# The banded attention's path through DRAM: sixteen heads of a key side by side, strips of 48 keys for 32 rows, k rows kept in four runs, normalization factors computed sooner

## The chip, the cores and the metric

One Trainium2 chip, all 8 cores, one launch. Each core runs the same program on its own 2048 of the 16384 tokens (with 8 tokens of halo on either side) and no core talks to another. The metric is the device time in microseconds of the slowest core; lower is better.

## The reference, cut to what matters

One layer: banded attention with a residual and a layer norm, then a mixture of experts with a shared expert and a second layer norm. The change touches the attention alone.

```python
q = ln(silu(x @ Wq));  k = ln(silu(x @ Wkv[:, :C]));  v = silu(x @ Wkv[:, C:])     # ln over each head of 64
wp = silu(x @ Wwin + bwin)                       # 16 widths, 16 sharpnesses a token
width = sigmoid(wp[:, :H]) * 8 + 0.5;  sharp = sigmoid(wp[:, H:]) * 9.5 + 0.5
scores[l, h, w] = dot(q[l, h], k[l + w - 8, h]) * SCALE            # 17 keys: w = 0..16
attn = softmax(scores - (1 - sigmoid((width - |w - 8|) * sharp)) * 10000)
out[l, h] = sum_w attn[l, h, w] * v[l + w - 8, h]
x = layernorm(x + silu(out @ Wout));  x = layernorm(x + ffn(x))
```

## The kernel before, in words

Attention runs in 27 steps `s` (the loop `for s in range(NS)` that every engine's program has). Token tiles of 112 queries (19 of them, the last of 32) pass through it: tile `i4 = s - 4` has its scores computed, tile `i5 = s - 5` its softmax, tile `i6 = s - 6` its weights applied to v; tile `mo` of 128 tokens has its output projection at 7 steps behind its last query, `mt` its first layer norm at 8. In steps 0 to 19 the q and k projections of a unit of four tiles are made as well, two heads' worth of features at a time (`proj`, `stat_q`, `stat_k`, line 704 and lines 770 to 787). From step 20 the shared expert's matmuls fill the places of the projections (`fill`, lines 907 and 917; three to four of them a step in steps 21 to 24). After step 26 come the rest of the shared expert, the routing, 39 tiles of the experts and the output.

**The band through DRAM.** `scores` (line 803) makes for each query all 128 keys of its tile: 8 heads in each of two halves `w`, two PSUM banks in each half. ScalarE copies them (`scores_out`, line 1745) to the SBUF tiles `sw[0]` and `sw[1]`, head of 8 innermost, so one float is written every 32 bytes. SyncE (SP) stores each half to `sc_dram` (line 527) in full, 112 rows of 4 KB, and reads the diagonal band of 17 keys a query back into `band` (line 560) by a row step of 2056 elements in place of 2048, two runs of 544 bytes a row. The softmax's weights take the reverse way: `prb` goes on the diagonal into `aw_dram` (line 538, runs of 272 bytes), which is zero elsewhere, and comes back in full as `wide` (line 570); TensorE transposes it (`att_turn`, line 826) and multiplies it with v.

**The factors.** The layer norm of k needs a mean and a factor for each key and head. They come from small matmuls over k and its square (`stat_k`: k is the stationary operand, taken with every fourth column, so that row p of the result holds keys 4p to 4p+3), then `unit_stats` (VectorE), `unit_variance` (GpSimd), `unit_rstd` (ScalarE: a table load, logarithm, exponential, a table load) and `unit_table` (GpSimd). SP stores the result `kt`, 116 rows of 512 bytes, to `kt_dram` (line 546) in steps 4, 8, 12, 16 and 20, and reads each tile's rows back as `rkb` (line 513). A tile's `rkb` and `band` are used one step later: `softmax_a` (lines 1264 to 1287) is the first thing on VectorE in a step, and `penalty_b` on GpSimd adds `rkb` too.

**The order on each engine is written out by hand** and every engine runs it in order. On SP a step holds: the two stores of `sw`; the store of `prb` (it waits for `v_sm`, the end of the softmax); in the five factor steps the store of `kt` (waits for `g_kt`); the load of `rkb` (behind `m_kt`, the landing of `kt`); the load of `band` (behind `m_sw`, the landing of the stores); the load of `wide`; the stores and loads of x. Nothing overtakes. On ScalarE: `scores_out(0)`, q, `band_tanh` of the tile in softmax, `scores_out(1)`, q, k, `window_out`, `unit_rstd`, k and so on. On GpSimd: `penalty_a`, `rstd_x`, `high_part` (waits for the normed x), `unit_table`, `penalty_b`. GpSimd's own DMA queue (software, q0) carries loads and casts of weights meanwhile: xT at steps 4, 8 and 12, a cast of 1 MB at each of steps 7 to 16, the shared expert's weights at 17 to 20, casts of the down weights at 20 to 23, expert weights from 23.

## Time and profile before

| | |
|---|---|
| time, median of 3 runs (lowest to highest) | 997.92 us (997.02 to 1020.87) |
| the profiled execution, its time | 992.9 us |
| its span on the slowest core (core 4) | 991.3 us |
| spans of the other cores | 968.1 to 984.5 us |
| mean granted TensorE clock, core 4 | 0.944 |
| attention's steps 4 to 26 | from 64 us to about 600 us |

The rows further down are all from core 4 of this execution. Times in them are microseconds from the start of the span, unless marked ns.

### The profile page before, as it was taken

How to read it: one execution, taken by the hardware profiler on the slowest of the kernel's cores; microseconds unless marked ns; L12 is line 12 of the kernel's file. 1: busy time of each engine (PE TensorE's matmuls, PEld its weight loads, DVE VectorE, ACT ScalarE, POOL GpSimd, SP SyncE). 2: the span in 40 equal slices, each digit the busy share in tenths (PEclk: the TensorE clock that was granted, in tenths of full speed). 3: DMA queues.
4: the chain of work that ended last, by engine and by line, in shares of the span. 5: the costliest groups of instructions: out<-in, count | busy, mean ns of one | idle time of the engine just before them, and what ended most of it. 6: DMA issues, size and time to landing. Idle time of an engine off the chain costs nothing.

```text
span 991.3 us, 19373 instructions; the slowest of 8 cores (968.1 to 991.3 us)
## 1 busy us (share of the span) xinstructions
PE 829.9 (84%) x5799; PEld 457.7 (46%) x5799; DVE 439.2 (44%) x956; ACT 364.7 (37%) x602; POOL 345.3 (35%) x451
## 2 busy tenths in 40 slices
PE   1997996999899889885877988798998989978595
PEld 1664653556556656542334444344444444433242
DVE  2224571667467656645445526322332323321243
ACT  0244443366556455562422231022222222222265
POOL 3012332223322333332211111235665666645233
PEclk9998998799989799997989999999999999999798
DMA  9987688877897657899987999999889878897686
GB/s 132 185 153 154 140 174 156 169 172 162 189 192 197 175 143 188 207 158 195 177 147 139 201 172 225 275 298 249 128 121 175 161 137 127 121 250 89 179 296 239
DMA packets 82717, 177.08 MB, mean 179 GB/s; under 512 B 11576, under 2 KB 26108, under 8 KB 82620
## 3 DMA queue, kind: packets, MB, share of 16 engines
q0 software_dynamic: 39872, 74.98, 50.6%
q1 hardware_dynamic: 42748, 100.86, 34.0%
q8 instruction: 54, 0.88, 0.4%
q14 instruction: 43, 0.35, 0.1%
HBM read 154.22 MB, written 84.77 MB: 241 GB/s over the span
## 4 chain that ended last, share of the span: by engine, by line
PE 40%; DMA 35%; issue 9%; DVE 8%; ACT 5%; POOL 2%; DVEq 1%; SPq 0%; POOLq 0%; ACTq 0%
DMA x1dram<-yh,toks 20%; PE ps L704 8%; PE ps L1146 5%; DMA scdram<-sw 4%; PE ps L727 4%; DMA band<-scdram 4%; PE ps L1051 4%; PE ps L715 4%; PE ps L917 3%; DMA ktdram<-kt 3%; ACT sw L1745 3%; PE ps L907 2%; DMA WQK<-Wk 2%; DMA hsdram<-hsb 2%; PE ps L826 1%
## 5 line engine op out<-in xcount | busy, mean ns | idle before, releaser
L2166 POOL DMA_INDIRECT x1dram<-yh,toks x78 | 122.2, 1566 | 113.1 <-DMA x1dram<-yh,toks 91.6
L704 PE MATMUL ps<-XT,WQK 128*128 128x448 bf16 (+3 forms) x640 | 139.4, 367 | 14.1 <-DMA WQK<-Wk 14.1
L1051 PE MATMUL ps<-wall,xgT 128*128 x624 | 150.1, 384 | 1.0 <-issue 1.0
L1051 PE MATMUL ps<-wall,hTt 128*128 x312 | 78.3, 396 | 29.0 <-DVE yh L1628 23.0
L1628 DVE TENSOR_SCALAR yh<-ps,probs 128x512 f32<-128x512 f32 x39 | 29.3, 750 | 147.6 <-DMA x1dram<-yh,toks 140.0
L704 PEld LDWEIGHTS ps<-XT,WQK 128*128 128x128 bf16 x640 | 62.2, 104 | 65.3 <-issue 24.2
L1051 PEld LDWEIGHTS ps<-wall,xgT 128*128 128x128 bf16 x624 | 59.1, 99 | 58.7 <-issue 4.9
L917 PE MATMUL ps<-XT,SGU 128*128 128x512 bf16 x256 | 65.3, 401 | 21.4 <-DVE lgall L1363 21.2
L1745 ACT COPY sw<-ps 112x512 f32<-112x512 f32 (+1 forms) x76 | 76.9, 1119 | 15.5 <-PE ps L803 15.2
L1884 ACT ACTIVATE yh<-ps,probs 128x512 f32<-128x512 f32 x39 | 26.8, 687 | 150.7 <-PE ps L1051 99.8
L715 PE MATMUL ps<-WV,XT 128*128 128x512 bf16 x304 | 73.6, 388 | 2.8 <-ACT kr L1736 2.8
L2039 POOL TENSOR_SCALAR ust<-ust 128x1 f32<-128x1 f32 x16 | 4.5, 281 | 187.5 <-DVE ust L1342 187.5
L1146 PE MATMUL ps<-SD,hs 128*128 128x512 bf16 x256 | 57.9, 390 | 11.4 <-DVE xs L1648 11.4
L1051 PEld LDWEIGHTS ps<-wall,hTt 128*128 128x128 bf16 x312 | 30.9, 99 | 73.9 <-issue 49.9
L907 PE MATMUL ps<-XT,SGU 128*128 128x512 bf16 x256 | 62.5, 388 | 1.4 <-ACT sil L1794 1.4
L727 PE MATMUL ps<-WO,XT 128*128 128x512 bf16 x256 | 60.1, 379 | 0.0
L1272 DVE TENSOR_TENSOR band<-band,rkb 112x272 f32<-112x272 f32 (+1 forms) x19 | 11.0, 580 | 97.0 <-DMA band<-scdram 96.8
L2148 POOL DMA_INDIRECT xg<-xbdram,toki x39 | 39.4, 1010 | 35.9 <-PE ps L1032 15.3
L917 PEld LDWEIGHTS ps<-XT,SGU 128*128 128x128 bf16 x256 | 25.7, 102 | 55.4 <-issue 28.3
L1618 DVE TENSOR_TENSOR hb<-sg,ps 128x512 bf16<-128x512 f32 x39 | 26.7, 684 | 47.5 <-PE ps L1051 47.4
L1867 ACT ACTIVATE sg<-ps 128x512 f32<-128x512 f32 x39 | 23.3, 596 | 62.9 <-PE ps L1051 62.9
L1736 ACT ACTIVATE vr<-ps 128x512 bf16<-128x512 f32 x38 | 22.7, 596 | 64.2 <-PE ps L715 64.2
(230 smaller groups left out, 1438.0 us busy)
## 6 DMA issues: line engine op xcount, KB each, us to landing
scdram<-sw SPq DMA_DIRECT2D x36, 448.0 KB, 7.0
wall<-wgbdram SPq DMA_DIRECT2D x5, 2048.0 KB
xr<-x SPq DMA_DIRECT2D x16, 512.0 KB, 10.1
x1dram<-xr SPq DMA_DIRECT2D x16, 512.0 KB, 7.2
xs<-x1dram SPq DMA_DIRECT2D x16, 512.0 KB, 5.3
out<-xs SPq DMA_DIRECT2D x16, 512.0 KB, 3.6
wide<-awdram SPq DMA_DIRECT2D x18, 448.0 KB, 5.3
wdbdram<-Wd POOLq DMA_DIRECT2D x6, 1024.0 KB, 20.8
```

The lines of the kernel that those rows point to most:

```text
L704: ins = pe.matmul(pP[use % 2][:, 0:w], WQK[:, at + 128 * k:at + 128 * k + 128], xt(k, col, w), start=k == 0, stop=k == 7)
L715: ins = pe.matmul(pP[use % 2][:], xt(k, TQ * i, 128), WV[:, 1024 * k + 512 * gi:1024 * k + 512 * gi + 512], start=k == 0, stop=k == 7)
L727: ins = pe.matmul(pP[use % 2][:], xt(k, 128 * m, 128), WO[:, 1024 * k + 512 * gi:1024 * k + 512 * gi + 512], start=k == 0, stop=k == 7)
L907: ins = pe.matmul(g[:], SGU[:, at + 128 * c:at + 128 * c + 128], xt(c, 512 * tb, 512), start=c == 0, stop=c == 7)
L917: ins = pe.matmul(u[:], SGU[:, at + 4096 + 128 * c: at + 4096 + 128 * c + 128], xt(c, 512 * tb, 512), start=c == 0, stop=c == 7)
L1051: ins = pe.matmul(out, lhsT, w.bitcast(BF16), start=first, stop=last)
L1146: ins = pe.matmul(b[z][:], hs[:, at:at + 128], SD[:, 1024 * c + 512 * z: 1024 * c + 512 * z + 512], start=c == 0, stop=c == 7)
L1628: v.tensor_scalar(yh[2 * (t % 2) + 1][:], dpair[1][:], probs[:, t:t + 1], None, ALU.mult).then_inc(v_y, 1)
L1745: ins = a.copy(view(sw[w], 4 * h, [[1, 4], [8, 128]], n), view(pS[h], 0, [[128, 4], [1, 128]], n))
L1884: a.activation(yh[2 * (t % 2)][:], dpair[0][:], AF.Copy, scale=probs[:, t:t + 1]).then_inc(a_y, 1)
L2148: q.indirect_dma_start(out=xg[t % 3][:], out_offset=None, in_=xb_dram, in_offset=bass.IndirectOffsetOnAxis(ap=toki[:, t:t + 1], axis=0)).t ...
L2166: q.indirect_dma_start(out=half_rows, out_offset=bass.IndirectOffsetOnAxis(ap=toks[z][:, t:t + 1], axis=0), in_=yh[2 * (t % 2) + z][:], in ...
```

## The change

What it does, part by part:

- **Heads.** The 16 heads of a key lie side by side: `sw` is one tile [128, 2048] with position 16·key + head, and so are `sc_dram`, `band`, `pen`, `prb`, `aw_dram` and `wide`. A band row is one run of 272 elements: 1088 bytes for the scores, 544 for the weights. ScalarE's copy writes one float every 64 elements in its innermost loop. Views with an outer pair of 8 heads lose that dimension.
- **Strips.** The store of `sw`, the load of `wide` and the zeroing of `aw_dram` go in strips: for rows r to r+31 only keys r to r+47, four DMAs a tile (32, 32, 32 and 16 rows; 3072 or 2048 bytes a row for the scores, half of that for the weights). The store waits for both halves.
- **k rows.** A k row of 464 keys is kept in four runs of 116, key 4m+r at 116r+m. ScalarE reads the projection with step 4 out of PSUM and writes it packed; `stat_k` reads its stationary operand packed; `scores` takes its 128 keys as four runs of 32.
- **Biases.** The three one-row matmuls that add a bias (three bf16 parts of a float) become one with three rows, in `window` and in `router`.
- **Factors.** On ScalarE `unit_rstd` goes ahead of `window_out` (in step 20 straight behind `scores_out`), on GpSimd `unit_table` ahead of `high_part`, on SP the store of `kt` ahead of that of `prb`. Loads of weights and x are issued in the same steps as before.

```diff
+def row_groups(n):
+    return [(r, min(32, n - r), 16 * min(48, 128 - r)) for r in range(0, n, 32)]
+def groups_until(i, step=1):
+    return 16 * sum(len(row_groups(nq(j))) for j in range(i, -1, -step))
...
-        onesb = sb("onesb", [1, 128], BF16, low)
+        onesb = sb("onesb", [3, 128], BF16, low)
-        sw = [sb(f"sw{j}", [128, 1024], F32, sa) for j in range(2)]
+        sw = sb("sw", [128, 2048], F32, sa)
...
@@ prog_sync (SP) @@
             for j in range(3):
-                sp.dma_start(out=aw_dram[j], in_=wide[0][:]).then_inc(m_zero, 16)
+                for r, k, cols in row_groups(TQ):
+                    sp.dma_start(out=aw_dram[j][r:r + k, 16 * r:16 * r + cols],
+                                 in_=wide[0][0:k, 0:cols]).then_inc(m_zero, 16)
...
-                    for w in range(2):
-                        if i4 >= 3 and w == 0:
-                            sp.wait_ge(m_g[(i4 - 3) % 2], 16 * ((i4 - 3) // 2 + 1))
-                        sp.wait_ge(a_S, 2 * i4 + w + 1)
-                        sp.dma_start(out=bass.AP(sc_dram[i4 % 3].tensor, 1024 * w,
-                                                 [[2048, n], [1, 1024]]),
-                                     in_=sw[w][0:n, :]).then_inc(m_sw[w], 16)
-                if i5 is not None:
-...
+                    if i4 >= 3:
+                        sp.wait_ge(m_g[(i4 - 3) % 2], 16 * ((i4 - 3) // 2 + 1))
+                    sp.wait_ge(a_S, 2 * i4 + 2)
+                    for r, k, cols in row_groups(n):
+                        sp.dma_start(out=sc_dram[i4 % 3][r:r + k, 16 * r:16 * r + cols],
+                                     in_=sw[r:r + k, 16 * r:16 * r + cols]
+                                     ).then_inc(m_sw, 16)
                 if s and s % 4 == 0 and s <= 20:
...
+                if i5 is not None:
...
+                    sp.wait_ge(v_sm, i5 + 1)
+                    sp.dma_start(out=bass.AP(aw_dram[i5 % 3].tensor, 0,
+                                             [[2064, n], [1, CPT]]),
+                                 in_=prb[i5 % 2][0:n, :]).then_inc(m_sca, 16)
...
-                    sp.wait_ge(m_sw[0], 16 * (i4 + 1))
-                    sp.wait_ge(m_sw[1], 16 * (i4 + 1))
-                    sp.dma_start(out=view(band[i4 % 2], 0,
-                                          [[8 * K17, 2], [1, 8 * K17]], n),
+                    sp.wait_ge(m_sw, groups_until(i4))
+                    sp.dma_start(out=band[i4 % 2][0:n, :],
                                  in_=bass.AP(sc_dram[i4 % 3].tensor, 0,
-                                             [[2056, n], [1024, 2], [1, 8 * K17]])
+                                             [[2064, n], [1, CPT]])
...
-                    sp.dma_start(out=wide[i5 % 2][0:n, :],
-                                 in_=bass.AP(aw_dram[i5 % 3].tensor, 0,
-                                             [[2048, n], [1, 2048]])
-                                 ).then_inc(m_wide[i5 % 2], 16)
+                    for r, k, cols in row_groups(n):
+                        sp.dma_start(out=wide[i5 % 2][r:r + k, 16 * r:16 * r + cols],
+                                     in_=aw_dram[i5 % 3][r:r + k, 16 * r:16 * r + cols]
+                                     ).then_inc(m_wide[i5 % 2], 16)
...
@@ prog_tensor @@
-                for j in range(3):
-                    ins = pe.matmul(pST[0:n, 384:416], onesb[0:1, 0:n],
-                                    bias3[0:1, 64 * j:64 * j + 32],
-                                    start=False, stop=j == 2)
+                ins = pe.matmul(pST[0:n, 384:416], onesb[0:3, 0:n], bias3[0:3, 0:32],
+                                start=False, stop=True)
...
-                              view(kr[u % 2], 464 * c + j, [[4, w]]),
+                              kr[u % 2][:, 464 * c + 116 * j:464 * c + 116 * j + w],
                               selk[:], start=True, stop=True)
-                                    view(s2k[n % 2], j, [[4, w]]),
+                                    s2k[n % 2][:, 116 * j:116 * j + w],
...
-                            kr[u % 2][64 * h:64 * h + 64,
-                                      464 * c + TQ * j:464 * c + TQ * j + 128],
+                            view(kr[u % 2], 464 * c + TQ // 4 * j,
+                                 [[116, 4], [1, 32]], 64, 64 * h),
...
-                                       view(wide[i % 2], 1024 * w + t, [[8, 128]], n),
+                                       view(wide[i % 2], 8 * w + t, [[16, 128]], n),
...
@@ prog_vector: b3, by_head @@
-                return view(t, 0, [[8 * K17, 2], [8, K17], [1, 8]], n)
+                return view(t, 0, [[16, K17], [1, 16]], n)
-                return view(t, 0, [[8 * K17, 2], [1, 8], [8, K17]], n)
+                return view(t, 0, [[1, 16], [16, K17]], n)
...
@@ prog_scalar @@
-                    dst = kr[u % 2][:, 464 * c:464 * c + w]
+                    dst = view(kr[u % 2], 464 * c, [[116, 4], [1, w // 4]])
-                a.activation(dst, src[:, 0:w], AF.Silu).then_inc(a_P, 1)
+                got = view(src, 0, [[1, 4], [4, w // 4]]) if kind == "k" else src[:, 0:w]
+                a.activation(dst, got, AF.Silu).then_inc(a_P, 1)
...
-                    a.wait_ge(m_sw[w], 16 * i)
+                    a.wait_ge(m_sw, groups_until(i - 1))
                 for h in range(2):
-                    ins = a.copy(view(sw[w], 4 * h, [[1, 4], [8, 128]], n),
-                                 view(pS[h], 0, [[128, 4], [1, 128]], n))
+                    ins = a.copy(view(sw, 8 * w + 4 * h, [[1, 4], [16, 4], [64, 32]], n),
+                                 view(pS[h], 0, [[128, 4], [32, 4], [1, 32]], n))
...
                     scores_out(i4, 1)
+                if s == 20:
+                    unit_rstd(4)
                 fill(s, 1)
...
                 fill(s, 2)
+                if s and s % 4 == 0 and pj:
+                    unit_rstd(s // 4 - 1)
                 if s < NAT:
                     window_out(s)
-                if s and s % 4 == 0 and projecting(s - 1):
-                    unit_rstd(s // 4 - 1)
...
@@ prog_gpsimd @@
                     rstd_x(mt)
-                    high_part(mt)
                 if s and s % 4 == 0 and projecting(s - 1):
                     unit_table(s // 4 - 1)
+                if mt is not None:
+                    high_part(mt)
```

## Rows read from the trace of the kernel before

**Rows 1.** The page's first part: engine, busy us, share of the span, instructions.

```profile
PE 829.9 (84%) x5799; PEld 457.7 (46%) x5799; DVE 439.2 (44%) x956; ACT 364.7 (37%) x602; POOL 345.3 (35%) x451
```

**Rows 2.** Engines' busy time by stretch: length, busy us (instructions), granted clock, DMA share, GB/s.

```profile
159.30:198.40 39.10, 27.66 (x195) 15.70 (x194) 17.93 (x33) 12.37 (x21) 10.09 (x16) 0.74 0.79 167
198.40:219.90 21.50, 20.78 (x194) 13.22 (x192) 15.23 (x30) 12.25 (x21) 6.78 (x10) 1.00 0.65 160
263.70:292.90 29.20, 24.51 (x194) 13.93 (x192) 18.08 (x35) 12.20 (x21) 10.61 (x16) 0.88 0.84 194
441.00:545.00 104.00, 75.13 (x521) 37.38 (x519) 50.24 (x103) 30.36 (x47) 20.12 (x31) 0.90 0.87 159
570.00:592.00 22.00, 20.25 (x123) 9.84 (x122) 6.64 (x13) 7.15 (x12) 4.51 (x7) 1.00 1.01 159
```

**Rows 3.** The chain that ended last, one undisturbed step: start us, us, what.

```profile
198.98 2.03 ACT sw L1745 x2
...
207.33 0.25 PE ps L740 x3
...
209.77 0.05 PE ps L770
...
212.26 0.11 PE ps L786
```

**Rows 4.** TensorE in order of time: start, us, instructions [idle before, what ended it].

```profile
172.55 0.94 PE L826 MATMUL ps<-sb_ident,wide 112*128 112x112 bf16 x8 [8.45 <-DMA wide<-awdram]
...
201.14 0.43 PE L803 MATMUL ps<-kr,qr 64*112 64x128 bf16 x8 [0.72 <-ACT sw L1745]
```

**Rows 5.** The chain that ended last, steps 7 to 9.

```profile
125.79 9.82 DMA scdram<-sw
...
151.78 11.61 DMA ktdram<-kt
...
163.92 6.90 DMA band<-scdram
```

**Rows 6.** ScalarE in order of time, step 8.

```profile
144.52 0.54 ACT L1736 ACTIVATE kr<-ps 128x464 bf16<-128x464 f32 x1
...
148.61 1.28 ACT L1677 ACT_TABLE_LOAD   x1
```

**Rows 7.** GpSimd in order of time, step 12.

```profile
252.50 0.57 POOL L2040 TENSOR_TENSOR ust<-ust,sb_gb 128x1 f32<-128x1 f32 x1
255.30 1.04 POOL L1989 CAST xhi<-xr 128x1024 bf16<-128x1024 f32 x1 [2.23 <-DVE xr L1349]
256.30 1.69 POOL L2016 TENSOR_TENSOR kt<-stc,kt 116x32 f32<-116x32 f32 x2
```

**Rows 8.** The chain that ended last, steps 12 and 13.

```profile
258.07 3.99 DMA ktdram<-kt
...
262.58 5.61 DMA band<-scdram
```

**Rows 9.** The chain that ended last, steps 20 to 22.

```profile
436.34 10.48 DMA ktdram<-kt
...
447.34 5.17 DMA band<-scdram
...
458.75 13.37 DMA scdram<-sw
...
489.87 15.96 DMA scdram<-sw
```

**Rows 10.** Groups by line and shape on ScalarE: count, busy us, mean ns, idle before.

```profile
L1745 ACT COPY sw<-ps 112x512 f32<-112x512 f32 x72 | 72.9, 1119 | 11.2 <-PE ps L803 10.9
...
L1736 ACT ACTIVATE wbuf<-ps 128x512 f32<-128x512 f32 x32 | 19.1, 597 | 29.8 <-PE ps L727 29.8
...
L1736 ACT ACTIVATE kr<-ps 128x464 bf16<-128x464 f32 x25 | 13.9, 556 | 20.9 <-PE ps L704 20.5
```

**Rows 11.** SP in order of time, step 12: the store of `prb`.

```profile
253.87 0.32 SPq L538 DMA_DIRECT2D awdram<-prb  x1
```

More of the change, by code:

```diff
@@ L877, in router @@
                               wr2[:, 16 * c:16 * c + 8], start=False, stop=False)
-                for j in range(3):
-                    ins = pe.matmul(pA[:, 0:8], onesb[:],
-                                    bias3[0:1, 64 * j + 32:64 * j + 40],
-                                    start=False, stop=j == 2)
+                ins = pe.matmul(pA[:, 0:8], onesb[:], bias3[0:3, 32:40],
+                                start=False, stop=True)
                 ins.then_inc(p_A, 1)
```

82 lines of the change are left out of this document (43 added, 39 removed).

## The prediction

> **What bounds the kernel now.** The first view is the page's first part [rows 1]: TensorE is busy 84% of the span, every other engine under half. So there are two things to ask: what TensorE waits for, and what it does that could be shorter. The second view is the table by stretch, cut at the starts of the steps [rows 2]. The reader is to compare an undisturbed step (198.4 to 219.9, 21.5 us long, 20.78 busy, clock 1.00) with the disturbed ones. Steps 10, 11, 14 and 15 are of the first kind and TensorE sets their pace. Step 9 takes 39.1 us and step 13 takes 29.2, both for the same work, an excess of 17.6 and 7.7; steps 21 to 23 take 104 us with 75.1 busy. They come right behind a step with a store of the factors `kt`. The third view, the chain that ended last, says why: in step 9 it runs through the landing of `kt` (11.61 us) and of `rkb` and `band` (6.90) [rows 5], in step 13 through 3.99 and 5.61 [rows 8], in steps 20 to 22 through `kt` (10.48) and then twice through the store of the scores (13.37, 15.96) [rows 9]. The fourth view, TensorE in order of time, shows where that ends: 8.45 us idle for `wide`, which is queued on SP behind `rkb` and `band` [rows 4]; and while it idles its clock falls to 0.74 of full speed on average of the step [rows 2], so the busy part grows too, 27.66 us for what takes 20.78.
>
> So three kinds of terms: work that TensorE saves in steps it bounds, stalls behind the factor chain, and stalls behind the stores.
>
> **Packed k rows.** In an undisturbed step a statistics matmul over k advances the chain by 0.11 us, one over q by 0.05 [rows 3]. They have 116 and 112 columns to load; what differs is that k's are taken with step 4. Packed they should take 0.05. 16 such matmuls a step save 16 x 0.06 = 1.0; I take 0.9. It counts fully in the 12 steps 4 to 15, half in steps 0 to 3 (there the second chunk of eight waits for its square anyway), and about 0.2 in steps 16 to 19, whose rows have 68 columns: 10.8 + 1.8 + 0.8, less 0.9 for step 8, in front of a stall: 12.5 us. Bounds 0 (step 4 isn't the reason) and 15.
>
> **Biases.** Three matmuls advance the chain by 0.25 us [rows 3], one by a third. That is 0.17 x 19 for the window; the router's three have one of the same kind, at most 0.17 x 16. Where TensorE sets the pace that leaves about 4 us, between 2 and 6.
>
> **Factors sooner.** On ScalarE the first table load stood at 148.61, behind `window_out`; it can now start when the k copy of 144.52 is done, at 145.1 [rows 6]: 3.5 us sooner. In step 12 the rows of GpSimd show the other half: `unit_table` ran at 256.30 behind `high_part` at 255.30, which had waited for the normed x; `rstd_x` was done at 253.07 [rows 7]. With the table's own 1 to 1.7 us `kt` is stored at about 254.6 in place of 258.07 [rows 8], 3.5 sooner. The landing of `kt` I leave as it is: its rows stay 116 of 512 bytes, and 58 KB that take 11.61 us here and 3.99 there [rows 5, 8] are not slow for their bytes. The load of `rkb` and `band` (6.90 and 5.61) has half the runs for `band` (112 in place of 224, beside 112 of `rkb`), so about a third less: 2 us. Together `band` arrives 5.5 us sooner.
> The Trainium skill, "DMA: Bandwidth & Descriptors", in its section on why a DMA increments its semaphore by 16, says that a transfer issued from SP is spread over the largest number of engines up to 16 that divides its outer sizes: 4 for 116 rows, 16 for 112 or 32. By that rule four engines carry 29 rows of `kt` each, between whatever the software queue has on them, and lighter strips on SP's own queue do little for it; without it one might take 4 us off each landing, some 8 us more in the sum.
> - Step 9: the 8.45 us that TensorE waits fall to about 3, and half of the 6.9 us that the low clock cost (27.66 less 20.78) goes: 9 us.
> - Step 13: `band` landed at 268.19, 4.5 us into the step; it would land 1 us ahead of it. All of the 7.7 goes but some: 7 us.
> - Steps 5, 8 and 17 have smaller stalls of the same kinds (in step 7 the load of `band` waited 9.82 us for the second store [rows 5]): 5 us for the three.
> What is late next there is `v_sm`: the load of `band` is queued on SP behind the store that waits for it (253.87 [rows 11]), and it ends with the step's own work.
> Against it: `window_out` now stands behind two table loads and four activations, about 3.5 us. `stat_q` of the second chunk waits for it, some 2 us later than it runs now; `stat_k` and v are queued behind. I take 0.8 us for each of steps 4, 8, 12 and 16: 3 us, between 0 and 8. Putting the store of `prb` behind that of `kt` delays it in step 12 from 253.87 [rows 11] to about 254.9; `wide` is needed a step later, so that costs nothing.
>
> **Strips.** Stores of a tile fall from 2 x 448 KB to 320 KB, loads of `wide` from 448 to 160. In steps 21 and 22 the last store takes 13.37 and 15.96 us to land [rows 9] and `band` waits for it. The strips hold a third of the bytes and half the rows; but they queue behind the same x and hidden stores, so I take 5 us off each, and then `v_sm` becomes the wait. The chain of steps 20 to 23: `kt` 3.3 sooner, `band` 1.7, a store 5, `band` 2, a store 5: 17 us of the 104. Bounds: 5 (only the factors) and 33 (all of it but the 71 us that TensorE needs). Four issues in place of one at 0.32 us each [rows 11] make the last strip 1 us later than a single DMA, on the path in few steps: 1 us in all.
>
> **The copies of ScalarE.** A score copy with one float every 32 bytes takes 1119 ns, a packed float output of the same length 597 [rows 10]. The new one writes every 256 bytes; no row has that step. TensorE waits for the first pair in each step: 2.03 us of copies [rows 3], 0.72 us idle [rows 4]. I take 1119, the nearest row. Bounds: 597 takes the whole idle time, 0.72 x 19 = 14 us gained; double, 2240, makes every pair 2.2 us longer. The k copy (556 ns [rows 10]) now reads PSUM with step 4: between 556 and, by the ratio of the score copy, 1040. It has slack of 2 us and more, but in steps 0 to 3 the last statistics wait for it: 1 us, between 0 and 3. The transposes take their stationary rows every 32 bytes in place of 16; VectorE's sums and maxima every 64 in place of 32: nothing, bounded by 0.06 us (what step 4 costs a load) x 16 x 19 = 18 us against, and by 2 us for.
>
> **Given back.** Behind attention the DMA engines are full (share 1.01 at 570 to 592 [rows 2]) with expert weights whose issue is tied to the steps and so moves along. 4 us of the 17 from steps 21 to 23 are squeezed back.
>
> **Sum**, against the profiled execution: 12.5 + 4 + 9 + 7 + 5 - 3 + 17 - 1 - 1 - 4 = 45.5 us. 992.9 (1.6 of it outside the span) becomes 947.4. The median of the runs is 5 above that execution, so 952; I say 950, as the slowest core is the one with the longest stalls (the others end at 968 to 985) and has most to gain.
>
> **Rivals.**
> 1. *The factor chain stays late, or the end gives it back.* `kt` is 116 rows in little packets beside casts and weight loads; stored sooner, it meets more of them and lands when it did. Or the weight loads behind attention, already at share 1.01, can't be moved. For: 11.61 and 10.48 us for 58 KB in steps with weight loads, 3.99 in step 12 [rows 5, 8, 9]. Against: step 12 loads xT too. Of the 38 us of the stall terms about 14 remain: 992.9 - 45.5 + 24 = 971, so 975 as a median.
> 2. *The wide write step is cheap.* The Trainium skill, "Vector Engine (DVE) Microarchitecture Reference", in its section on stream behaviour, measured that single words at a small step of 24 words cost 2.5 ns a column and at large hops 1.7; that is for VectorE. As a mechanism here: if the copy shortens to 860 ns (halfway between 1119 and 597 [rows 10]), the pair takes 0.5 us less and the idle 0.72 becomes 0.2, 19 times: 10 us, and the chain in steps 21 and 22 gains 1 more; 940.
> 3. *The write step is dear, and it ends slower.* If a copy takes 2240 ns or more, each pair is 2.2 us longer. The first pair stops TensorE, the second delays q's copy, whose product it needs 1.4 us later: 2.2 + 1.5 us in each of 19 steps is 70 us, against a gain of 45: 1020. It decides from about 1800 ns. Against: no strided form in the trace costs more than twice its packed one.
> 4. *The strided PSUM read or the transposes' loads are what counts*: up to 18 + 3 us of cost, 970.
>
> **How the numbers follow.** Forecast (940 to 960): 0.50. Rival 1: 0.22. Rival 2, with larger gains in steps 21 to 23 (915 to 940): 0.15. Rival 4: 0.08. Rival 3: 0.05. The range from 922 to 976 leaves out rival 3, a part of rival 1 and the low end of rival 2. A measurement of this kernel tells some 2% from no change: 978 and 1018. Under 978: the forecast, rival 2, most of rivals 1 and 4, 0.88; within 2%: 0.08; slower: 0.04.
>
> **What would show it.** In the profile after: the L786 pieces at 0.05 us; steps like 198 to 220 at about 20.5 us; the store of `kt` in step 8 at 11 us after the step's start in place of 14.7, and step 9 under 31 us, step 13 under 23; the stores of scores in steps 21 and 22 landing in 11 us or less and the three steps in about 87; ScalarE's score copy near 1119 ns and the idle time before the second scores at 0.7. The prediction is wrong if that copy's mean has moved by hundreds of ns, if the landing of `kt` grows as much as its issue moved, or if steps 4, 8, 12 and 16 grow by more than 2 us.

## The result and the profile after

The changed kernel takes 963.85 us (median of 4 runs, 962.99 to 964.63), 0.966 of the kernel before [0.9639, 0.9686]. In a second group of runs it took 954.87, a ratio of 0.9631 [0.9559, 0.9703]. So 34 to 37 us are gained, where 48 were forecast. Executions in which one die ran at a lower clock than the other are left out of every time and ratio from here on; the profile of `casts_late` is of such an execution (1044.87 us), and its rows are from core 4, whose span (995.9 us) and clock (0.930) are like those of its undisturbed executions.

The slowest core is now core 7 (span 961.6), the others end at 948.6 to 959.1. Before they ended at 968.1 to 991.3. The median core gains 20.3 us (977.2 to 956.9), the slowest 29.7: a third of the 29.7 is that core 4 no longer stands 14 us behind the median.

The page's first part, as in [rows 1], now of core 7; TensorE is busy 18 us less and its share is the same:

```profile
PE 811.5 (84%) x5729; PEld 437.0 (45%) x5729; DVE 442.0 (46%) x961; ACT 361.2 (38%) x602; POOL 343.7 (36%) x451
```

Core 4 by stretch, to be held against [rows 2]: step 9, step 10, step 13, and step 21 up to the last transposes of `wide` (the same work took 103.4 us before).

```profile
157.00:186.40 29.40, 22.72 (x189) 13.47 (x190) 18.19 (x34) 12.19 (x21) 11.48 (x16) 0.88 0.70 161
186.40:207.00 20.60, 19.82 (x189) 12.27 (x190) 14.74 (x30) 12.09 (x20) 6.65 (x10) 1.00 0.58 140
249.00:274.40 25.40, 21.91 (x187) 12.67 (x189) 18.39 (x35) 11.97 (x21) 10.49 (x16) 0.93 0.76 196
418.00:508.90 90.90, 73.71 (x489) 36.85 (x495) 49.12 (x102) 29.93 (x47) 20.17 (x31) 0.92 0.83 154
```

The undisturbed step went from 21.5 to 20.6 us. On this core step 9 went from 39.1 to 29.4, step 13 from 29.2 to 25.4. But core 4 was the worst core before. Here is the length of each step, from the first `scores` matmul of one to that of the next, as the median of the eight cores. `after_again` is a second profile of the changed kernel, called the repeat below; the rows under it are those of the experiments.

```
step               4    5    6    7    8    9   10   11   12   13   14   15   16   17   18   19   20   21
before          15.6 22.8 16.6 16.6 22.0 31.3 21.6 21.6 22.3 29.1 21.5 21.0 21.4 22.9 19.2 19.6 21.9 30.4
after           17.9 18.0 15.7 15.7 20.4 31.6 20.6 20.6 21.9 21.1 20.6 20.0 21.8 19.1 18.9 18.9 23.6 25.1
after_again     17.6 17.2 15.7 15.7 20.4 30.9 20.6 20.6 21.9 21.1 20.6 20.0 21.7 19.2 18.9 18.9 23.6 25.3
k_step4         18.3 16.2 16.4 16.4 21.1 31.0 21.3 21.3 22.6 21.9 21.3 20.8 22.3 19.4 19.0 18.9 24.2 25.3
no_strips       17.9 20.2 15.7 15.7 20.7 32.2 20.6 20.6 21.9 25.8 20.6 20.0 22.2 21.4 18.9 18.9 24.2 25.3
act_order_und.  15.6 21.0 15.7 15.7 20.7 31.1 20.6 20.6 21.7 21.8 20.6 20.0 19.9 21.3 18.9 18.9 20.2 26.4
orders_undone   15.6 21.2 15.7 15.7 20.7 31.6 20.6 20.6 21.7 22.2 20.6 20.0 20.4 20.1 18.9 18.9 20.3 25.4
three_undone    15.4 22.9 16.4 16.4 21.1 30.7 21.3 21.3 22.0 25.5 21.3 20.8 20.1 23.9 19.0 18.9 20.2 32.6
casts_early     17.6 17.3 15.7 15.7 20.4 31.1 20.6 20.6 21.9 21.6 20.6 27.8 24.8 19.6 18.9 25.1 25.8 25.1
quiet8          17.9 17.6 15.7 16.1 20.4 20.6 20.6 30.6 28.5 21.6 20.6 20.0 22.1 19.1 19.5 18.9 24.3 25.3
spread8         17.9 18.1 15.7 15.7 20.4 20.6 20.6 20.6 21.9 24.5 20.6 20.1 21.5 19.2 19.3 18.9 23.6 25.3
```

Two things stand out in the first three lines: step 9 has hardly moved on the median core (31.3 to 31.6 and 30.9), and steps 4 and 20 have grown by 2.3 and 1.7 us. From the last scores (the second half of step 22's) to the last transposes of `wide` it took 56.6 us before and 55.4 after: little gained there either. Counted from the first scores of step 22 the stretch is 67.6 us before, 65.6 after and 66.1 in the repeat.

The chain of core 4, start and length; in it the landings that answer to [rows 5, 8, 9]:

```profile
147.18 10.95 DMA ktdram<-kt
...
158.61 2.97 DMA band<-scdram
...
239.57 5.19 DMA ktdram<-kt
...
245.24 5.43 DMA band<-scdram
...
435.89 9.02 DMA band<-scdram
...
454.89 14.47 DMA scdram<-sw
...
469.43 3.38 DMA band<-scdram
```

`kt` of step 8 still takes 10.95 us (11.61 before), and the last store of scores 14.47 (15.96 before), though that is the landing of a single strip: the last tile has 32 queries, so its scores are one transfer of 32 rows and 96 KB, where before they were two of 128 KB. `kt` of step 20 has left the chain.

`kt` of step 8 lands when the cast beside it does. On core 4 the cast of `Wu` was issued at 141.28 and took 16.7 us, until 158.0; `kt`, stored at 147.18, landed at 158.13. The issue on GpSimd, and its line among the DMA issues (count, KB, us to landing):

```profile
141.28 0.78 POOL L2061 DMA_DIRECT2D wgbdram<-Wu  x1
...
wgbdram<-Wu POOLq DMA_DIRECT2D x1, 1024.0 KB, 16.7
```

The other cores and step 12 show the same: where the cast is still under way when `kt` is stored, `kt` lands with it or at most some 2 us ahead of it. As medians of the eight cores, in us from the start of the step:

```
                  kt stored   kt landed   cast landed
before, step 8         14.2        24.9          25.1
after,  step 8         10.9        21.7          22.4
before, step 12        16.1        19.1          19.3
after,  step 12        12.2        17.3          17.5
before, step 16        14.4        16.4          12.5
after,  step 16        11.4        13.4          10.8
```

In step 16 the cast is over before `kt` is stored, and `kt` takes 2.0 us.

TensorE of core 4 in step 9, with its idle time in brackets, and two rows of VectorE:

```profile
162.84 0.69 PE L836 MATMUL ps<-sb_ident,wide 112*128 112x112 bf16 x8 [1.51 <-DMA wide<-awdram]
...
169.70 0.94 PE L836 MATMUL ps<-sb_ident,wide 112*128 112x112 bf16 x8 [4.41 <-DVE att L1257]
```

```profile
161.80 0.68 DVE L1285 TENSOR_TENSOR band<-band,rkb 112x272 f32<-112x272 f32 x1 [12.32 <-DMA band<-scdram]
...
169.00 0.56 DVE L1257 COPY att<-ps 128x896 bf16<-128x896 bf16 x1
```

The 8.45 us for `wide` [rows 4] have become 1.51, but behind them TensorE waits 4.41 for VectorE's copy of `att`, which stands in VectorE's queue behind the first softmax steps, and these wait for `band` (161.58). The granted clock of the step is 0.88 (0.74 before) and its busy time 22.72 for what takes 19.82 in step 10.

ScalarE and GpSimd did what the change says [rows 6, 7]: the first table load starts at 144.00, right behind the k copy, and `unit_table` runs ahead of `high_part`:

```profile
143.37 0.56 ACT L1750 ACTIVATE kr<-ps 128x464 bf16<-128x464 f32 x1 [0.71 <-PE ps L716]
144.00 1.28 ACT L1690 ACT_TABLE_LOAD   x1
...
147.95 0.20 ACT L1768 ACTIVATE wps<-ps 112x32 f32<-112x32 f32 x1 [0.18 <-issue]
```

```profile
238.96 0.52 POOL L2032 TENSOR_TENSOR kt<-stc,kt 116x32 f32<-116x32 f32 x2
241.29 1.04 POOL L2005 CAST xhi<-xr 128x1024 bf16<-128x1024 f32 x1 [1.81 <-DVE xr L1362]
```

Its price is TensorE's wait for `window_out` in step 4, 2.31 us, where 0.8 were forecast:

```profile
75.78 0.18 PE L780 MATMUL ps<-selq,sq 128*112 128x4 bf16 x1 [2.31 <-ACT wps L1768]
```

And the groups of core 4 by shape, from 60 to 540 us (count, busy us, mean ns, idle before), beside [rows 10]:

```profile
L1759 ACT COPY sw<-ps 112x512 f32<-112x512 f32 x72 | 69.4, 1070 | 8.9 <-PE ps L813 8.6
...
L836 PEld LDWEIGHTS ps<-sb_ident,wide 112*128 112x128 bf16 x288 | 23.4, 155 | 19.6 <-issue 16.5
...
L1750 ACT ACTIVATE kr<-ps 128x464 bf16<-128x464 f32 x26 | 14.4, 554 | 23.4 <-PE ps L716 23.4
...
L793 PEld LDWEIGHTS ps<-selk,kr 128*116 128x116 bf16 x104 | 12.7, 136 | 3.6 <-issue 0.9
```

The score copy takes 1070 ns with a step of 256 bytes (1119 with 32), the k copy 554 though it reads PSUM with step 4 (556), the transposes' loads of `wide` 155 with a step of 32 bytes. TensorE idles 0.64 us before the second scores of a step (0.72 [rows 4]).

### The profile page after: what moved, and what is told of

Same layout as the page of the kernel before. It is cut to its first block, busy times and chain, and to the rows that moved or that the text cites. A ratio compares the mean times of both kernels' runs of the same rounds, so it can differ in the third digit from the quotient of the medians.

```text
span 961.6 us, 19304 instructions; the slowest of 8 cores (948.6 to 961.6 us)
## 1 busy us (share of the span) xinstructions
PE 811.5 (84%) x5729; PEld 437.0 (45%) x5729; DVE 442.0 (46%) x961; ACT 361.2 (38%) x602; POOL 343.7 (36%) x451
## 4 chain that ended last, share of the span: by engine, by line
PE 40%; DMA 34%; issue 10%; DVE 7%; ACT 5%; POOL 3%; DVEq 0%; SPq 0%; ACTq 0%; POOLq 0%
DMA x1dram<-yh,toks 22%; PE ps L716 8%; PE ps L1154 5%; PE ps L727 5%; PE ps L739 4%; DMA scdram<-sw 3%; PE ps L925 3%; ACT sw L1759 3%; PE ps L915 2%; DMA ktdram<-kt 2%; DMA band<-scdram 2%; PE ps L1059 2%; DMA WQK<-Wk 2%; DMA hsdram<-hsb 2%; PE ps L836 1%
## 5 line engine op out<-in xcount | busy, mean ns | idle before, releaser
L716 PE MATMUL ps<-XT,WQK 128*128 128x448 bf16 (+3 forms) x640 | 132.9, 354 | 13.6 <-DMA WQK<-Wk 13.6
L1641 DVE TENSOR_SCALAR yh<-ps,probs 128x512 f32<-128x512 f32 x39 | 29.3, 751 | 155.8 <-DMA x1dram<-yh,toks 144.1
L1900 ACT ACTIVATE yh<-ps,probs 128x512 f32<-128x512 f32 x39 | 26.8, 687 | 162.8 <-PE ps L1059 87.8
L716 PEld LDWEIGHTS ps<-XT,WQK 128*128 128x128 bf16 x640 | 60.1, 101 | 60.7 <-issue 18.2
L1759 ACT COPY sw<-ps 112x512 f32<-112x512 f32 (+1 forms) x76 | 73.3, 1070 | 13.6 <-PE ps L813 12.4
L1808 ACT ACTIVATE sil<-ps 128x512 f32<-128x512 f32 x32 | 19.0, 597 | 73.5 <-PE ps L915 73.5
L1385 DVE TENSOR_TENSOR hsb<-sil,ps 128x512 bf16<-128x512 f32 x32 | 21.8, 685 | 52.5 <-PE ps L925 39.5
```

Of the source, the lines that this page charges most:

```text
L716: ins = pe.matmul(pP[use % 2][:, 0:w], WQK[:, at + 128 * k:at + 128 * k + 128], xt(k, col, w), start=k == 0, stop=k == 7)
L1641: v.tensor_scalar(yh[2 * (t % 2) + 1][:], dpair[1][:], probs[:, t:t + 1], None, ALU.mult).then_inc(v_y, 1)
L1759: ins = a.copy(view(sw, 8 * w + 4 * h, [[1, 4], [16, 4], [64, 32]], n), view(pS[h], 0, [[128, 4], [32, 4], [1, 32]], n))
L1900: a.activation(yh[2 * (t % 2)][:], dpair[0][:], AF.Copy, scale=probs[:, t:t + 1]).then_inc(a_y, 1)
```

## The experiments

All times are medians; a ratio is to the kernel before on the same chip, and times of different groups of runs are compared by their ratios only. Theory A: what is left in steps 9 and 22 to 24 is the traffic of the software queue (the casts of weights), beside which every transfer of the band's path lands late. Theory B: it is the transfers' own shape or their own queue. The first four runs undo or add one part.

**k rows with step 4.** The k row in one run again: the copy out of PSUM, `stat_k`'s operands and the keys of `scores` as before. With it the score copy writes one float every 64 bytes in place of every 256. All else is as changed.

```diff
-                              kr[u % 2][:, 464 * c + 116 * j:464 * c + 116 * j + w],
+                              view(kr[u % 2], 464 * c + j, [[4, w]]),
...
-                    dst = view(kr[u % 2], 464 * c, [[116, 4], [1, w // 4]])
+                    dst = kr[u % 2][:, 464 * c:464 * c + w]
...
-                    ins = a.copy(view(sw, 8 * w + 4 * h, [[1, 4], [16, 4], [64, 32]], n),
+                    ins = a.copy(view(sw, 8 * w + 4 * h, [[1, 4], [16, 128]], n),
```

> The changed kernel with the k rows kept in one run again: stat_k takes its stationary operand with step 4, ScalarE copies k from packed PSUM, scores reads 128 adjacent keys, and the score copy writes every 64 bytes in place of every 256. First theory (the packed stationary operand is worth 0.9 us in each step that TensorE bounds): undisturbed steps go from 20.6 to 21.5 us, the whole from 963.9 to about 976. Rival (the shorter step comes from the biases or from other work, and the gap between 0.11 and 0.05 us lies in the 116 columns): steps stay at 20.6, time within 2 us of 963.9. The score copy, 1070 ns now and 1119 with 32 bytes: if the step of the write sets it, it moves with 64 bytes.

966.42 us, ratio 0.9725 [0.9669, 0.9782]. The loads of `stat_k` are back at 199 ns, and TensorE-bound steps take 21.3 in place of 20.6:

```profile
L793 PEld LDWEIGHTS ps<-selk,kr 128*116 128x116 bf16 x104 | 20.7, 199 | 3.2 <-issue 0.5
```

Over steps 4 to 21 the medians add up to 7 us more (377.8 against 371.6 and, in the repeat, 369.9), and the stretch ahead of step 4 to 1.5: the packed rows are worth 8.5 us, not 12.5. Steps whose end something else sets (5, 9, 13, 18 and on) give nothing for them.

**The store of `kt` in two pieces**, 112 rows and 4.

```diff
-  sp.dma_start(out=bass.AP(kt_dram[u].tensor, 0, [[128, 116], [1, 128]]), in_=kt[u % 2][0:116, :])
+  for r, k in ((0, 112), (112, 4)):
+      sp.dma_start(out=bass.AP(kt_dram[u].tensor, 128 * r, [[128, k], [1, 128]]), in_=kt[u % 2][r:r + k, :])
```

> The changed kernel with the store of kt in two parts, 112 rows and 4 rows, in place of 116 rows. First theory (a transfer of 116 rows runs on four DMA engines, 29 rows each, one behind every packet of the software queue): in step 8 the landing falls from 10.95 us to 4 or less, step 9 from about 29 to 33 us to 23 to 25, the whole by 5 to 8 us, to about 957. Rival (kt waits for what SP queued ahead of it, or for the software queue as a whole): landing stays at 9 to 11 us, the time at 964.

957.81 us, ratio 0.9636 [0.9579, 0.9694]: no difference. `kt` of step 8 landed after 7.8 us on the median core in place of 10.7, and step 9 stayed at 31.9. The chain of core 4 shows where it went:

```profile
143.79 5.99 DMA ktdram<-kt
...
150.25 9.13 DMA band<-scdram
```

5.99 and 9.13 in place of 10.95 and 2.97. `kt` no longer landed with the cast (18.8 us into the step, the cast at 23.8, on the median core), yet `band` landed 5.8 us into step 9, where it was 5.7. The Trainium skill, "DMA: Bandwidth & Descriptors", section "Why a DMA increments its semaphore by 16 and not by 1", has a transfer spread over the largest number up to 16 that divides its outer sizes. The landing agrees (10.95 to 5.99), the step's length does not depend on it.

**ScalarE's order undone.** `unit_rstd` behind `window_out` again, and in step 20 at its old place.

```diff
-                if s == 20:
-                    unit_rstd(4)
...
-                if s and s % 4 == 0 and pj:
-                    unit_rstd(s // 4 - 1)
                 if s < NAT:
                     window_out(s)
+                if s and s % 4 == 0 and projecting(s - 1):
+                    unit_rstd(s // 4 - 1)
```

> The changed kernel with unit_rstd back behind window_out on ScalarE (and back at its old place in step 20); the orders on GpSimd and SP stay changed. First theory (window_out behind two table loads costs TensorE 2.3 us in step 4 and 0.5 to 1.8 in steps 8, 12 and 16, and the sooner kt gives back more in step 9 only): steps 4, 8, 12 and 16 shrink by 6 us together, step 9 grows by 3, 5 by 1; the whole is 2 us faster, about 962. Rival (the ScalarE order is what made kt early): steps 5, 9, 13 and 17 grow by 3 us or more each, the whole is 970 or more.

958.57 us, ratio 0.9647 [0.9579, 0.9715]: no difference. Steps 4, 16 and 20 are 2.3, 1.9 and 3.4 us shorter than with the move, the steps behind them 3.0, 2.2 and 1.3 longer. Over steps 4 to 21 the medians add up to 370.6 us, with the move to 371.5 and 369.7. The move only shifts time from a step to the one before it.

**No strips.** `row_groups` returns one group of full rows.

```diff
-    return [(r, min(32, n - r), 16 * min(48, 128 - r)) for r in range(0, n, 32)]
+    return [(0, n, 2048)]
```

> The changed kernel with the store of the scores, the load of wide and the zeroing of aw each one transfer over all rows and all 2048 columns again (896 and 448 KB a tile in place of 320 and 160). First theory (bytes matter little, as the landing of the scores in the last steps is set by what is queued ahead on SP, 14.5 us for a last strip of 32 KB): steps 21 to 23 longer by 3 to 6 us, step 9 by 1 to 3, the whole 970. Rival (the strips carry the gain of the last steps): steps 21 to 23 go back to 104 us, step 9 grows by 5 us or more, the whole 985 or more.

972.97 us, ratio 0.98 [0.9748, 0.9852]. Some 15 us slower than kt_split and act_order_undone on the same chip: in steps 5, 13 and 17 (2.2, 4.7 and 2.3 us), not in 21, and 3.5 us behind the first scores of step 22. What the strips did for step 13 shows in the landing of `kt`. In step 12 it takes 7.6 us on the median core without them and 5.1 with them (4.4 in the repeat), and again it lands with the cast, here 20.2 us into the step, the cast at 20.4. Core 4:

```profile
239.93 7.10 DMA ktdram<-kt
```

The second group repeats the changed kernel beside three others.

> The changed kernel itself, as the control of this group: the absolute times of two groups of runs differ by some 1% (the kernel before took 997 us in one and 991 in another), so single edits are to be read against this one. Expected: 0.966 of the kernel before (958 where that takes 991). The expert loop, which was 283.5 us long in the first profile and 278 to 282 in four variants of it: if the growth of 7 us belongs to the change it is over 281 again, if it is scatter it may be anything from 277 to 284.

954.87 us. The expert loop is 278.2 us long (283.5 in the first profile, 276.7 before). The two profiles of the changed kernel differ by 5 us there, so no growth of the loop is shown.

**All three moves undone**, on GpSimd and SP too.

```diff
@@ GpSimd @@
                     rstd_x(mt)
+                    high_part(mt)
                 if s and s % 4 == 0 and projecting(s - 1):
                     unit_table(s // 4 - 1)
-                if mt is not None:
-                    high_part(mt)
@@ SP: the store of kt back behind the store of prb @@
```

> All three moves put back: on ScalarE the two table loads and roots of the factors stand behind the window's product, on GpSimd the factor table behind the high part of x, on SP the store of the probabilities ahead of the store of kt; packed k, strips and joined biases stay. Theory 1 (the moves are what makes steps 9 and 13 short): the store of kt in step 12 is issued 16 us into the step in place of 12, steps 9 and 13 grow by 3 and 4 us, some 6 to 10 us slower than the changed kernel in all. Theory 2 (its landing ends with other traffic whenever it is issued, and the shorter step 13 comes from half the runs of band): within 3 us of the changed kernel.

958.9 and 960.2 us in two runs, against 952.8 to 958.0 for the repeat of the changed kernel: too few to tell apart. Step 9 is the same (31.6), step 13 grows by 1.1. `kt` of step 12 is issued 16.5 us into the step in place of 12.2, but it lands sooner:

```profile
240.42 1.92 DMA ktdram<-kt
```

1.92 us on core 4 where it took 5.19. On the median core it lands after 2.0 us where the repeat takes 4.4: of the 4.3 us that the store comes sooner some 2 arrive. Over steps 4 to 21 the medians add up to 370.2 us, the same as with the three moves. Theory 2 is nearer, though what it says of the runs of `band` was not tested by itself.

**The x and hidden transfers behind the scores** in steps 20 and 21.

`tail(s)` holds the stores of x1 and `xb`, the load of x and the stores of the hidden rows. For these two steps it is called behind the next step's stores of `sw`, and so ahead of the load of `band`.

```diff
+                if s - 1 in (20, 21):
+                    tail(s - 1)
...
+                if s not in (20, 21):
+                    tail(s)
```

> In steps 20 and 21 the stores of x1 and of its high part, the load of x and the stores of the hidden rows are issued behind the next step's stores of scores, so these find SP's queue empty. Theory 1 (a store of scores, even one third of the bytes, lands late because of what SP's queue still carries): the last strip of step 21 lands in under 6 us in place of 14.5, steps 21 to 23 lose 8 to 15 us and the time 5 to 10. Theory 2 (the 16 engines are full of expert weights of the software queue and each queue gets its share whatever is ahead): it lands in 10 us or more still, and the time stays within 2 us. Theory 3 (TensorE is bound there by VectorE's work on the router): the strip lands early, steps 22 and 23 stay as they are.

955.65 us, ratio 0.9635 [0.9561, 0.971]: no difference. On core 4 the last store lands in 8.13 us in place of 14.58 (the repeat), and `band` takes 10.92 in place of 4.03:

```profile
435.92 8.13 DMA scdram<-sw
...
444.11 10.92 DMA band<-scdram
```

So a part of the store's landing did come from SP's own queue (7.8 us on the median core in place of 14.8), and `band`, which now has the same x and hidden transfers ahead of it, pays it back.

**The six down casts late**, all in step 24.

```diff
-                for n in {20: (0,), 21: (1, 2), 22: (3, 4), 23: (5,)}.get(s, ()):
+                for n in {24: (0, 1, 2, 3, 4, 5)}.get(s, ()):
```

> The six loads with a cast of the expert's down weights that the software queue gets in steps 20 to 23 are all issued in step 24. Theory 1 (SP's own queue makes the scores late): their landing stays at 9 to 15 us. Theory 2 (the casts fill the engines): landings of the scores and of kt in steps 20 to 23 fall to 3 to 6 us, steps 21 to 23 lose 8 us or more; but the weights then arrive later and the head of the expert loop grows by up to as much, so the time is between 8 us less and 5 us more.

1002.85 us, ratio 1.0122 [1.0048, 1.0197]: the expert loop starts at 650.7 in place of 593.5. But the stretch from the last scores to the last transposes is 49.8 us long in place of 56.4, and from the first scores of step 22 it is 52.9 in place of 66.1. The issues of DMAs between 380 and 500 us of core 4 (count, KB each, median us to landing), first of the repeated changed kernel, then of this one:

```profile
scdram<-sw SPq DMA_DIRECT2D x7, 96.0 KB, 6.9
...
awdram<-prb SPq DMA_DIRECT2D x3, 59.5 KB, 6.9
```

```profile
scdram<-sw SPq DMA_DIRECT2D x7, 96.0 KB, 1.9
...
awdram<-prb SPq DMA_DIRECT2D x4, 59.5 KB, 1.6
```

The same strips through the same queue, with the x and hidden transfers where they were, land in 1.9 us when the casts are gone. The last store takes 1.8 us on every core, where the median of the repeat is 14.8. Theory A holds there, and a cast is not to be put off. Can it be put earlier?

**The down casts early.**

```diff
-                for n in {20: (0,), 21: (1, 2), 22: (3, 4), 23: (5,)}.get(s, ()):
+                for n in {14: (0,), 15: (1,), 18: (2,), 19: (3,), 23: (4, 5)}.get(s, ()):
```

> Holding back the six loads with a cast of the expert's down weights made steps 21 and 22 to 24 shorter by some 12 us together, and the expert loop start 57 us later. Here they are spread over steps with a free share of the DMA engines: 14, 15, 18, 19, and the last two in step 23, behind the last load of scores. Theory 1 (those casts, running beside the stores of scores and kt of steps 20 to 22, are what the strips ran into): the last stores land in 3 to 8 us, from the last scores to the last transpose of wide 50 us in place of 57, the loop starts on time, 943 to 950 where the changed kernel takes 957 (ratio 0.950 to 0.957). Theory 2 (the traffic only moves, and costs in steps 14 to 19 what it gives in 20 to 22): 0.962 to 0.968.

967.85 us, ratio 0.9693 [0.9626, 0.976]: no better. Last scores to last transposes took 48.9 us, 7 less, but steps 15, 16, 19 and 20 grew by 7.8, 3.0, 6.2 and 2.2: what the casts saved behind step 20 they cost in the steps to which they went, and mostly one step later, in the step that uses what was loaded beside them.

**Steps 8 and 9 without software traffic.** Their two casts in steps 10 and 11, the load of xT in 10.

```diff
-                if s in (4, 8, 12):
-                    load_xT(s // 4 + 1)
+                if s in (4, 10, 12):
+                    load_xT({4: 2, 10: 3, 12: 4}[s])
-                if 7 <= s < 17:
-                    precast(s - 7)
+                for n in {7: (0,), 10: (1, 2), 11: (3, 4), 12: (5,), 13: (6,),
+                          14: (7,), 15: (8,), 16: (9,)}.get(s, ()):
+                    precast(n)
```

> Step 9 is 28 to 33 us long in every variant, for work that takes 20.6. In steps 8 and 9 the software queue gets nothing here: their two casts of gate and up weights go to steps 10 and 11, the load of xT to step 10. Theory 1 (the same as in steps 21 and 22: casts beside them make kt, rkb, band and wide late): kt lands in under 5 us in place of 8 to 11, step 9 is 21 to 24 us long, 6 to 9 us less in all. Theory 2 (what is left of step 9 is VectorE's row of work and ScalarE's extra step, and the low clock behind it): kt lands early, step 9 stays above 27, under 3 us less in all.

970.36 us, ratio 0.9708 [0.9652, 0.9764], and the clearest answer of the series: `kt` lands in 2.0 us on every core and step 9 takes 20.6 us on every core. Core 4 in steps 9 to 12:

```profile
155.70:176.30 20.60, 19.78 (x189) 12.23 (x190) 14.81 (x28) 12.27 (x21) 6.83 (x11) 1.00 0.34 86
176.30:197.20 20.90, 19.78 (x187) 12.21 (x188) 12.33 (x25) 12.02 (x21) 5.42 (x6) 1.00 1.01 154
197.20:229.80 32.60, 21.84 (x187) 12.81 (x189) 15.78 (x32) 12.05 (x21) 7.49 (x11) 0.84 0.98 165
229.80:256.10 26.30, 23.11 (x187) 13.68 (x189) 14.82 (x30) 15.45 (x28) 10.04 (x19) 0.87 0.84 155
```

The last column but one is the DMA engines' share. It is 0.34 in step 9, which waits for nothing. Step 10, with two casts and xT, has 1.01 and loses nothing; step 11, which uses what was loaded beside them, is 12 us longer. VectorE's order and ScalarE's table loads were all still there in step 9, and it ran like any other step, at a clock of 1.00.

**Three parts undone:** packed k, strips and moves (the edits above together). Left are the joined biases and the one band layout.

> Packed k rows, strips and the three moves all undone; left of the change are the one band layout (16 heads of a key side by side, 112 runs of band, the score copy that writes every 64 bytes), and the joined biases. Singly they cost 9 to 10, 15 and about 3 us when undone. If their effects add up and the layout with the biases is worth the 4 to 6 us that are then left: 985 to 989 where before takes 992 (ratio 0.991 to 0.997). If the strips and the moves overlap (they shorten the same chain), it is faster than the sum says: 978 to 983 (ratio 0.985 to 0.990).

992.47 us, ratio 0.9942 [0.9876, 1.0008]. Taken singly from 0.9631 the k rows are worth 0.009, the strips 0.017, the moves some 0.004 (from their two runs): 0.030 in all, and together 0.031. Each ratio is known to some 0.006, and within that they add up. Step 21 is the exception: 32.6 us with all three undone, 25.3 to 26.4 with any single one undone. Why any two of them are enough there was not looked at.

**Quarters of casts**, the version that the others point to: the two casts of steps 8 and 9 in pieces of 32 rows (`precast_quarter(n, k)` casts rows 32k to 32k+31), xT back in step 8.

```diff
+                if 7 <= s < 17 and s not in (8, 9):
+                    precast(s - 7)
+                for n, k in {10: ((1, 0),), 11: ((1, 1),), 13: ((1, 2),), 14: ((1, 3), (2, 0)),
+                             15: ((2, 1), (2, 2)), 18: ((2, 3),)}.get(s, ()):
+                    precast_quarter(n, k)
```

> With the software queue silent in steps 8 and 9 step 9 took 20.6 us on all cores in place of 28 to 33, but two whole casts (1 MB each as written) in each of steps 10 and 11, and xT in step 10, cost 8 to 10 us in each of two steps out of 11 to 13. Here xT stays in step 8, and the two casts of steps 8 and 9 are cut into quarters of 256 KB: one each in steps 10, 11 and 13, two in 14, two in 15, one in 18. If a step bears its one cast and a quarter (share of the DMA engines 0.65, then about 0.8), and xT alone in step 8 is out of the way before kt is stored: kt lands in 2 to 4 us, step 9 takes 21 to 23, the steps behind it stay at 20.0 to 22, and the kernel gains 6 to 9 us on the changed one: a ratio to the kernel before of 0.955 to 0.960 where the changed kernel has 0.963 to 0.966. If xT or the quarters cost what they save: 0.962 to 0.970.

951.42 us, ratio 0.9596 [0.9546, 0.9646], the lowest of the series, though its interval overlaps those of the changed kernel (around 0.9631 and 0.9663), so that a gain of the whole is not shown. The end of attention is 4.8 us sooner on the median core than in the repeat (496.2 against 501.0). Core 4 in steps 9, 10 and 15:

```profile
151.20:171.80 20.60, 19.79 (x190) 12.24 (x192) 17.08 (x32) 12.37 (x21) 8.79 (x14) 1.00 0.42 104
171.80:192.50 20.70, 19.89 (x190) 12.29 (x192) 15.20 (x30) 12.09 (x21) 7.07 (x11) 1.00 0.84 161
...
279.90:309.20 29.30, 19.40 (x174) 11.67 (x173) 18.15 (x37) 11.40 (x19) 10.07 (x17) 0.83 0.66 139
```

`kt` of step 8 lands in 3.4 to 4.8 us with xT still in that step, and seven of eight cores have a step 9 of 20.6 us, so it was the casts more than xT. A step with a cast and a quarter bears it (0.84 in step 10, and neither it nor step 11 waits), one with a cast and two quarters doesn't always: step 15, behind step 14 with such a load, took 29.3 on this core, 26.8 on another, 20.0 to 21.0 on the rest. Step 13 pays 3.4 us on the median. A third of what step 9 gives goes there.

## Why the prediction was right or wrong

The direction, the mechanism of the undisturbed steps and the range held. The number, 950, and the forecast's own 940 to 960 were too low: 963.85. The terms, one by one:

- **Packed k rows: size off.** The reason was right: a load takes 199 ns with step 4 and 136 packed. It gave 8.5 us in place of 12.5, since 0.7 to 0.8 us a step came in place of 0.9, and in the disturbed steps nothing.
- **Biases.** 0.2 to 0.3 us a step are left with three parts undone (16.6 to 16.4, 21.6 to 21.3). That is some 4 us as forecast, but no run tells the joined biases from the band layout.
- **Step 9, 9 us: the step that failed.** Core 4 gained 9.7 us, the median core at most 0.4. The term was worked out from the worst core of one execution. There `band` landed 11.6 us into the step before and 5.0 after; on the median core it was 7.2 and 5.7. The 8.45 us for `wide` were to fall to 3 and half of what the low clock cost was to go. On the median core TensorE's waits for `wide` and `att` together fell only from 6.8 to 6.1 us, and the granted clock of the step went from 0.87 to 0.80 (0.82 in the repeat), so the busy time rose from 23.3 to 25.5 us. Step 9 of core 0 shows it, before and then after:

```profile
164.98:196.72 31.74, 24.65 (x190) 14.07 (x193) 18.94 (x37) 12.17 (x21) 10.20 (x16) 0.84 0.87 185
```

```profile
158.45:191.81 33.36, 25.73 (x189) 14.75 (x190) 19.29 (x37) 11.96 (x21) 10.22 (x16) 0.80 0.74 161
```

- **Where that wait sits.** On core 0 TensorE waited 5.30 us for `wide` and 0.93 for `att` before, and 2.65 and 4.34 after (the rows below). `wide` comes 2.7 us sooner into the step, and the wait reappears at VectorE's copy of `att`, queued behind the softmax that waits for `band`. No part of the prediction named that wait, though core 4 had 2.24 us of it before. What keeps `kt` and `band` late is the traffic of steps 8 and 9: without it nothing of the wait is left. Rival 1 came near it, but `kt` of step 8 did not land when it did before. It was stored 3.3 us sooner and landed 3.2 us sooner, with the cast beside it. The trace of before had the rows for it: 11.61 us for 58 KB in step 8, 3.99 in step 12 [rows 5, 8], and 2.0 in step 16, where no cast runs beside. Core 0, TensorE in step 9:

```profile
163.15 0.68 PE L836 MATMUL ps<-sb_ident,wide 112*128 112x112 bf16 x8 [2.65 <-DMA wide<-awdram]
...
169.93 0.94 PE L836 MATMUL ps<-sb_ident,wide 112*128 112x112 bf16 x8 [4.34 <-DVE att L1257]
```

- **Step 13, 7 us:** 8.0 on the median core, but in the main for another reason than the one given. Without strips 4.7 of them go, without the moves 1.1; with strips, moves and packed rows all undone 3.6 us of the 8.0 stay, which belong to the band layout and the biases. The prediction left the landing of `kt` as it was and expected little of lighter strips for it. The store comes 3.9 us sooner than before and takes 2 us longer to land, and without strips it takes 2.5 to 3.2 us longer still.
- **Steps 5, 8 and 17, 5 us:** 4.8, 1.6 and 3.8, of which the move on ScalarE only shifts some 5.
- **ScalarE's order, 0.8 us in each of steps 4, 8, 12 and 16:** 2.3 and 1.9 in steps 4 and 16, nothing in 8 and 12, and 3.4 in step 20, which had not been counted; in all about what the steps behind gain. The net of this move is zero within 1 us. The prediction had named more than 2 us in one of these steps as a sign of being wrong, and step 4 showed it. The 0.8 stood between its bounds without a row for the slack of `stat_q` in each step.
- **Steps 21 to 23, 17 us:** from the first scores of step 21 to the last transposes 12 on core 4 and 7 to 8 on the median core (98.5 us before, 90.7 and 91.4 after), 5 of them in step 21. Both stores were to land 5 us sooner. On the median core that of step 21 took 8.4 and 10.0 where it took 13.3, but the last took 14.1 and 14.8 where it took 13.6, though it is one of 96 KB in place of two of 128. Its bytes don't set this landing, and SP's own order only hands the wait to the next transfer; with the casts of steps 20 to 23 gone it is 1.8. The prediction looked at the queue in which the transfer stands, and the wait came with another.
- **Copies and reads of ScalarE, and the transposes:** nothing, as taken. Rivals 2, 3 and 4 are out: the copy takes 1070 ns at 256 bytes, 1057 at 64 and 1119 at 32, the k copy 554 ns (556 before), a load of `wide` 155 (154 before).
- **Given back, 4 us:** from the last transposes to the end each core took 446.7 us before, 453.9 and 447.6 after (medians): 1 to 7, not told apart from scatter.
- **The slowest core has most to gain:** true of this execution, 9.4 us of the 29.7. It made the sum, which was worked out on that core, look better than it was: on the median core 20.3 us came of the 45.5.

How a gain is passed on: in kt_split `kt` came 5 us sooner on core 4 and the load of `band` behind it took 6 longer. The Trainium skill, "DMA: Bandwidth & Descriptors", section "Queues, rings and completion order", has each engine take packets in turn from the queues for which it has work. The trace agrees as far as it goes: the last store takes 14.47 us beside casts and 1.8 without them. Which engines carried the casts was not looked at, and no run here shows the taking of turns itself, or why `kt` lands with the end of the cast.

## What to carry to other kernels

When a small transfer lands late, compare its landing in steps with and without other traffic before you cut its bytes, split it or issue it sooner: here the 2 us that it takes alone were to be had only when the casts were out of the way. A sum for the slowest core of one execution mixes a stall that all cores have with one that this core had; read the term on all cores. And traffic that can't be avoided may be cut into pieces that fit under each step's free share: here a second whole cast in a step made the step behind it up to 10 us longer on the median core (2.2 to 10.0), and a quarter of one beside the cast of step 10 cost nothing.

## What the hardware showed beside that

- ScalarE's copy of 512 floats costs 1.06 to 1.12 us at any of three write steps (32, 64, 256 bytes), 0.60 packed (an activation of 512 floats). It reads PSUM with step 4 at no cost (554 and 556 ns for 464 columns).
- A load of 116 stationary columns takes 199 ns with a step of 4 elements (8 bytes) and 136 packed. One of 128 columns with a step of 16 bytes takes 154, with 32 bytes 155: the step alone doesn't set it.
- TensorE's granted clock was low in step 9 wherever it had waited long, but it didn't go by the sum of the waits: 0.74 with waits of 8.45 and 2.24 us (core 4 before), 0.89 with one of 7.25 (core 1 before), 0.80 with 2.65 and 4.34 (core 0 after), and 1.00 in step 9 of quiet8 with none. In step 9 of core 4 before, 11.4 us of idle time came with 6.9 more in the busy part.
